# Gated cross-attention with a mixture of experts on one core: start addresses of the buffers in on-chip memory, and the first norm's transposes one step later

## The chip, the cores and the metric

The kernel runs on one core of a Trainium2 chip. The metric is the device time of one execution in microseconds (us), as the median of three runs. The engines are TensorE (PE for its matmuls, PEld for its weight loads), VectorE (DVE), ScalarE (ACT), GpSimd (POOL) and the queues that issue transfers (SP above all).

## The reference

x has the shape (32, 128, 128): batch b, position s, width d. Each position s has its own matrix, picked out of 32 by an index; a layer norm stands ahead of it, and ahead of a mixture of 15 experts with one shared expert.

```python
x = x + tanh(g_xattn[0]) * einsum('bsd,sod->bso', layernorm(x), ctx[itok])   # one matrix per position s
xt = layernorm(x)                                                            # n = 32*128 tokens
shared = relu(xt @ sW1 + sb1) @ sW2 + sb2
probs = softmax(xt @ router_W + router_b); top_p, top_i = top_k(probs, 3)    # cw: top_p at top_i, else 0
h  = relu(einsum('nd,edh->neh', xt, eW1) + eb1)                              # 15 experts, 128 -> 128 -> 128
ye = einsum('neh,ehd->ned', h, eW2) + eb2
x = x + tanh(g_ffn[0]) * (shared + einsum('ned,ne->nd', ye, cw))
```

## The kernel before

The 4096 tokens are cut into 8 blocks ("chunks" in the code, c = 0 to 7) of 512, which are 16 positions of 32 batch rows each. The main loop has 8 stages, one for each block, and a stage has 16 steps u = 0 to 15: u = 0 is the shared expert, u = 1 to 15 the routed ones. Every engine runs the same two loops over c and u in its own program; semaphores tie them together.

Each float32 operand of the experts' matmuls is split in two, a rounded part (`_hi`, type float32r) and the remainder (`_lo`), and a product takes three matmuls of 128 x 512. So a step of TensorE is six such matmuls: `first(c, u)` (L618, L619, L620) writes z of expert u, and `second(c, u - 5)` (L648, L649, L650) adds the output of the expert five steps back to `y_bank`. In the first five steps `second` still belongs to the block before. Between them VectorE makes t = max(z, -b1) times the gate (`scale`, L1200), ScalarE rounds it to `t_hi` (L914), and GpSimd or VectorE makes `t_lo` (L445, L1209).

What has to be done for later blocks is laid between these steps by tables of numbers, which `plan(c)` returns: while stage c runs, `B_USUAL` brings block c + 1 through its second norm's transposes, the router and the gates, and `A_USUAL` brings block c + 2 through its first norm, the cross attention and the second norm's statistics. `A_USUAL` is used in the stages 2 to 5. Within a step every engine does first its own part of the step and then what the tables set there, block c + 1 ahead of block c + 2.

The names that matter, with their lines:

- `xn`: the normed x of block c + 2 (ACT, L812). `transpose_xn` (PE, L498, key `transpose1`) turns it into `flip_bank`, `copy_xnT` (ACT, L834, key `copy1`) copies that to `xnT`, `cross` (PE, L536, key `cross`) multiplies `xnT` by the gathered matrices `ctx_of_pos` into `att_bank`, and `add_cross` (DVE, L1092, key `add`) adds the result to `x_sb`.
- `router` (PE, L575 and L577), then on DVE `shift_logits` (L1126 to L1139), on ACT `exps` (L857), on DVE `top_three` (L1144 to L1147), `sum_exps` (L1153, L1155) and `gates` (L1160 to L1173), then on PE `transpose_gates` (L594, step 9).
- `copy_y` (ACT, L884, at the end of step 3) frees `y_bank` when the block before is summed; `offsets_of` (PE, L673, step 5, between `first` and `second`) waits for it.
- `stats1` and `means1` (DVE, L1027 and L1035, in steps 3 and 4, table `LATE`): the statistics of block c + 3. They are there in the stages 2 to 4 alone.

Each buffer in on-chip memory is taken in the order of its `sb(...)` calls, which gives its start address. In the built program the first, `ident`, starts at byte 16,512 of each partition, 128 above a multiple of 512. With it `neg_ident`, `ctxT`, `w1_hi`, `w1_lo`, `w2_hi`, `w2_lo`, `w2_raw`, and, behind a run of small buffers and 640 unused bytes (`spacer`), `x_sb`, `xn`, `xn2`, `xnT`, `ctx_of_pos`, `x2_hi` and `x2_lo` start 128 above a multiple of 512. `gates_tok`, `gatesT`, `gatesT_parts`, `gates_all`, `t_all`, `t_hi`, `t_lo`, `y_sb` and `out_sb` start 384 above one. In `first` the weights `w1_*` are stationary and `x2_*` moves; in `second` the weights `w2_*` are stationary and `t_hi` or `t_lo` moves.

Of the kernel before, what the change touches and what calls it, by code (L numbers as in the profile page):

```python
# [5 lines left out]
F32R = mybir.dt.float32r  # L6
# [9 lines left out]
def gated_moe_block(nc, x, itok, ctx_w, g_xattn, g_ffn, router_W, router_b, sW1, sb1, sW2, sb2,  # L16
# [18 lines left out]
    T_SLOTS = 8  # L35
# [10 lines left out]
               norm2=12)  # L46
    LATE_4 = dict(stats1=4, means1=5, rsqrt1=5)
    LATE = dict(stats1=3, means1=4, rsqrt1=4)
    A_USUAL = dict(norm1=0, transpose1=3, copy1=3, cross=4, add=5, stats2=7, rsqrt2=9, norm2=10)
    B_USUAL = dict(transpose2=0, hi=0, lo=1, router=3, logits=4, exps=4, top3=5, sums=6, gates=7, transpose3=9,  # L50
                   copy3=8)
    Y_COPY = LAG - 2
# [1 line left out]
    def plan(c):  # L54
        if c == 0:
            return [(1, AB_1), (2, A_2)]
        if c == 1:
            return [(2, AB_2), (3, A_3), (4, LATE_4)]
        return [(c + 1, B_USUAL)] * (c + 1 < NCHUNK) + [(c + 2, A_USUAL)] * (c + 2 < NCHUNK) +\
            [(c + 3, LATE)] * (c + 3 < NCHUNK)  # L60
# [14 lines left out]
    BLOCK = 32  # L75
    PARTS_ROWS, GATE_ROWS = 2 * BLOCK + NE, 3 * BLOCK + NE
# [29 lines left out]
    with ctx:  # L106
        def sb(name, shape, dt=F32):
            return ctx.enter_context(nc.sbuf_tensor(name, shape, dt))
# [21 lines left out]
        b1T, neg_b1T = sb("b1T", [P, NE]), sb("neg_b1T", [P, NE])  # L130
        off_blocks = sb("off_blocks", [P, 3, BLOCK])
        selector = sb("selector", [PARTS_ROWS, NE], F32R)


        sb("spacer", [P, 160])

        NTILE = NCHUNK * TILES
        x_sb = sb("x_sb", [P, NTILE, D])
        xn = sb("xn", [P, TILES, D])
        xn2 = sb("xn2", [P, TILES, D])  # L140
        xnT = sb("xnT", [P, TILES, P])
        ctx_of_pos = [sb(f"ctx_of_pos{p}", [P, POS, P]) for p in range(2)]
        x2_hi = [sb(f"x2_hi{p}", [P, TOK], F32R) for p in range(2)]
        x2_lo = [sb(f"x2_lo{p}", [P, TOK], F32R) for p in range(2)]
        bn1, mean_var1 = sb("bn1", [P, NTILE, 6]), sb("mean_var1", [P, NTILE, 2])
        neg_mean1, neg_mean2 = sb("neg_mean1", [P, TILES]), sb("neg_mean2", [P, TILES])
        minus_half = sb("minus_half", [P, TILES])
        var_eps1, var_eps2 = sb("var_eps1", [P, NTILE]), sb("var_eps2", [P, TILES])
        rstd1, shift1 = sb("rstd1", [P, NTILE]), sb("shift1", [P, NTILE])
        bn2, mean_var2 = sb("bn2", [P, TILES, 6]), sb("mean_var2", [P, TILES, 2])  # L150
# [5 lines left out]
        kept = sb("kept", [P, TILES, E])  # L156
        struck = sb("struck", [P, TILES, EW])
        top8 = sb("top8", [P, TILES, 8])

        gates_tok = sb("gates_tok", [P, TILES, 4, BLOCK])  # L160
        gatesT = [sb(f"gatesT{p}", [GATE_ROWS, TOK]) for p in range(2)]
        gatesT_parts = [sb(f"gatesT_parts{p}", [PARTS_ROWS, TOK], F32R) for p in range(2)]
        gates_all = sb("gates_all", [P, E, TOK])

        t_all = sb("t_all", [P, T_SLOTS, TOK])
        t = [t_all[:, n, :] for n in range(T_SLOTS)]
        t_hi = [sb(f"t_hi{n}", [P, TOK], F32R) for n in range(T_SLOTS)]
        t_lo = [sb(f"t_lo{n}", [P, TOK], F32R) for n in range(T_SLOTS)]
        y_sb = sb("y_sb", [P, TOK])
        out_sb = [sb(f"out_sb{p}", [P, TILES, D]) for p in range(2)]  # L170
# [1185 lines left out]
```

## Time and profile before

| | |
|---|---|
| median of 3 runs | 246.11 us (245.66 to 247.3) |
| the profiled execution | 246.38 us, of which the span is 244.6 us |
| PE busy | 232.6 us, 95% of the span |
| DVE busy | 186.1 us, 76% |
| POOL busy | 161.4 us, 66% |
| ACT busy | 139.9 us, 57% |
| TensorE's granted clock | 0.992 of full speed, mean over the span |

The span leaves 1.8 us of the profiled execution outside. The matmuls of a row of the profile overlap (each is longer than the distance to the next), so TensorE's busy share is no measure of how near it is to its peak: the distance from start to start is. The share of busy time is a mean over stages; waits and their order are read in one stage.

### The profile page before, as it was taken

Reading aid. Unit: us, or ns where it says so; the run is one execution under the profiler, and the core shown is the slowest. Engines: PE = TensorE matmul, PEld = TensorE weight load, DVE = VectorE, ACT = ScalarE, POOL = GpSimd, SP = SyncE. Lnnn points to the kernel's source line nnn. Section 1 sums busy time; section 2 is a strip of 40 time slices with the busy share of each in tenths; the row PEclk is TensorE's granted clock in tenths of the full one; section 3 lists DMA queues with packets and bytes.
Section 4 is the critical chain, followed back from the end, with each engine's and each line's share of the span. In section 5 each row is a group of like instructions: output and inputs, shape, how many; then the busy total and the mean of one; then the engine's idle time right before and its main releaser. Section 6 shows DMA issues by size and latency. Waiting matters only on the chain.

```text
span 244.6 us, 4806 instructions
## 1 busy us (share of the span) xinstructions
PE 232.6 (95%) x1343; PEld 187.0 (76%) x1343; DVE 186.1 (76%) x528; ACT 139.9 (57%) x268; POOL 161.4 (66%) x178
## 2 busy tenths in 40 slices
PE   7779999999999999999999999999999999999993
PEld 7627678768878887788778878787878878887881
DVE  3675799887789689977898589976896798845661
ACT  1476867656844883478527773479447554554441
POOL 3222766868995866496847967497448775897840
PEclk9979999999999999999999999999999999999999
DMA  6995398429873499439914962298017901690101
GB/s 191 277 286 135 97 343 276 129 51 333 282 246 95 138 369 341 123 122 394 315 56 145 407 229 86 51 302 344 3 42 224 415 12 45 248 397 3 46 1 43
DMA packets 30684, 46.74 MB, mean 191 GB/s; under 512 B 4393, under 2 KB 23114, under 8 KB 28610
## 3 DMA queue, kind: packets, MB, share of 16 engines
q1 hardware_dynamic: 30080, 46.17, 56.4%
q10 hardware_dynamic: 578, 0.26, 0.5%
q8 instruction: 11, 0.18, 0.3%
q14 instruction: 15, 0.12, 0.2%
HBM read 36.73 MB, written 2.34 MB: 160 GB/s over the span
## 4 chain that ended last, share of the span: by engine, by line
PE 60%; DVE 15%; issue 8%; ACT 7%; POOL 5%; DMA 2%; ACTq 0%; DVEq 0%; POOLq 0%
PE z L618 8%; PE y_bank L648 8%; PE y_bank L650 8%; PE z L620 8%; PE y_bank L649 8%; PE z L619 8%; DVE t_all L1200 3%; POOL t_lo L445 2%; PE att_bank L536 2%; DVE gates_tok L1170 2%; ACT xn L812 2%; ACT t_hi L914 2%; PE flip_bank L498 2%; DMA x_sb<-in_x 2%; ACT xn L824 1%
## 5 line engine op out<-in xcount | busy, mean ns | idle before, releaser
L445 POOL TENSOR_TENSOR t_lo<-t_all,t_hi 128x512 fp32r<-128x512 f32 x97 | 127.4, 1327 | 47.3 <-ACT t_hi L914 47.0
L914 ACT ACTIVATE t_hi<-t_all 128x512 fp32r<-128x512 f32 x128 | 79.0, 627 | 70.8 <-DVE t_all L1200 69.3
L1200 DVE SCALAR_TENSOR_TENSOR t_all<-z,neg_b1T,gates_all 128x512 f32<-128x512 f32 x120 | 87.7, 743 | 21.4 <-PE z L620 18.5
L618 PE MATMUL z<-x_hi,w_hi 128*128 128x512 f32 x126 | 52.7, 418 | 0.2 <-ACT t_all L904 0.2
L648 PE MATMUL y_bank<-t_hi,w_hi 128*128 128x512 f32 x128 | 50.2, 392 | 0.0
L650 PE MATMUL y_bank<-t_lo,w_hi 128*128 128x512 f32 x128 | 50.0, 391 | 0.0
L649 PE MATMUL y_bank<-t_hi,w_lo 128*128 128x512 f32 x128 | 49.9, 390 | 0.0
L620 PE MATMUL z<-x_hi,w_lo 128*128 128x512 f32 x126 | 49.3, 391 | 0.0
L619 PE MATMUL z<-x_lo,w_hi 128*128 128x512 f32 x126 | 49.2, 391 | 0.0
L1209 DVE TENSOR_TENSOR t_lo<-t_all,t_hi 128x512 fp32r<-128x512 f32 x31 | 26.7, 861 | 9.7 <-ACT t_hi L914 9.7
L648 PEld LDWEIGHTS y_bank<-t_hi,w_hi 128*128 128x128 f32 x128 | 24.0, 188 | 5.5 <-ACT gates_all L889 0.4
L650 PEld LDWEIGHTS y_bank<-t_lo,w_hi 128*128 128x128 f32 x128 | 24.0, 188 | 5.3
L649 PEld LDWEIGHTS y_bank<-t_hi,w_lo 128*128 128x128 f32 x128 | 24.1, 188 | 5.3
L618 PEld LDWEIGHTS z<-x_hi,w_hi 128*128 128x128 f32 x126 | 23.7, 188 | 5.5 <-issue 1.8
L620 PEld LDWEIGHTS z<-x_hi,w_lo 128*128 128x128 f32 x126 | 23.7, 188 | 5.2
L619 PEld LDWEIGHTS z<-x_lo,w_hi 128*128 128x128 f32 x126 | 23.8, 189 | 3.5
L824 ACT ACTIVATE xn<-x_sb,shift,rstd 128x128 f32<-128x128 f32 x28 | 12.2, 484 | 6.0 <-POOL shift L426 6.0
L812 ACT ACTIVATE xn<-x_sb,shift,rstd 128x128 f32<-128x128 f32 x28 | 12.1, 482 | 1.5 <-POOL shift L406 1.5
L1113 DVE TENSOR_TENSOR x_lo<-flip_bank,x_hi 128x512 fp32r<-128x512 f32 x7 | 4.8, 690 | 6.2 <-ACT x_hi L853 6.2
L399 POOL TENSOR_TENSOR rstd<-var_eps,minus_half 128x4 f32<-128x4 f32 x8 | 8.7, 1082 | 0.7
L1027 DVE BATCH_NORM_STATS2 bn<-x_sb 128x6 f32<-128x128 f32 x32 | 6.9, 278 | 2.1 <-DMA x_sb<-in_x 2.1
L422 POOL TENSOR_TENSOR rstd<-var_eps,minus_half 128x4 f32<-128x4 f32 x7 | 7.3, 1040 | 0.6
(165 smaller groups left out, 266.2 us busy)
## 6 DMA issues: line engine op xcount, KB each, us to landing
gates_all<-gates_scratch SPq DMA_DIRECT2D x16, 1024.0 KB, 7.1
ctx_of_pos<-ctxT SPq DMA_DIRECT2D x112, 64.0 KB, 2.5
gates_all<-gates_scratch SPq DMA_DIRECT2D x14, 512.0 KB, 4.6
gates_all<-gates_scratch SPq DMA_DIRECT2D x8, 768.0 KB, 8.7
x_sb<-in_x SPq DMA_DIRECT2D x30, 64.0 KB, 2.1
out_dram<-out_sb SPq DMA_DIRECT2D x28, 64.0 KB, 1.7
gates_all<-in_ctx SPq DMA_DIRECT2D x3, 512.0 KB, 6.0
gates_all<-in_ctx SPq DMA_DIRECT2D x2, 256.0 KB, 7.9
```

What stands on the lines that cost most here:

```text
L445: pool.tensor_tensor(t_lo[n][:, :], t[n], t_hi[n][:, :].bitcast(F32), ALU.subtract).then_inc(t_lo_made_pool, 1)
L618: nc.tensor.matmul(zu, w1_hi[:, u, :], x2_hi[p][:, :], start=True, stop=False)
L619: nc.tensor.matmul(zu, w1_hi[:, u, :], x2_lo[p][:, :], start=False, stop=False)
L620: nc.tensor.matmul(zu, w1_lo[:, u, :], x2_hi[p][:, :], start=False, stop=True).then_inc(z_done, 1)
L648: nc.tensor.matmul(y_bank[:, :], w2_hi[:, u, :], t_hi[n][:, :], start=c == 0 and u == 0, stop=False)
L649: nc.tensor.matmul(y_bank[:, :], w2_lo[:, u, :], t_hi[n][:, :], start=False, stop=False)
L650: mm = nc.tensor.matmul(y_bank[:, :], w2_hi[:, u, :], t_lo[n][:, :], start=False, stop=ends)
L812: last = nc.scalar.activation(xn[:, i, :], x_sb[:, m, :], ACT.Identity, bias=shift1[:, m:m + 1], scale=rstd1[:, m:m + 1])
L824: last = nc.scalar.activation(xn2[:, i, :], x_sb[:, c * TILES + i, :], ACT.Identity, bias=shift2[:, i:i + 1], scale=rstd2[:, i:i + 1])
L914: nc.scalar.activation(t_hi[n][:, :], t[n], ACT.Copy).then_inc(t_hi_made, 1)
L1200: nc.vector.scalar_tensor_tensor(t[n], z[u % Z_BANKS][:, :], neg_b1T[:, u:u + 1], gates_all[:, u - 1, :], ALU.max, ALU.mult).then_inc(t_re ...
L1209: nc.vector.tensor_tensor(t_lo[n][:, :], t[n], t_hi[n][:, :].bitcast(F32), ALU.subtract).then_inc(t_lo_made_dve, 1)
```

## The change

The buffers are taken in another order, with 384 unused bytes ahead of them (`front`), and `spacer` is gone. `ident` then starts at byte 16,896, which is 33 times 512, and every buffer from `ident` to `out_sb` starts at a multiple of 512. `gates_tok`, `gatesT`, `gatesT_parts`, `gates_all`, `t_all`, `t_hi`, `t_lo`, `y_sb` and `out_sb` stand directly behind `x2_lo`; the small ones (`router_parts`, `selector`, `off_rows`, the indices, the biases, the statistics) stand last, at multiples of 32 bytes. No size, type or use of a buffer changes. In the table `A_USUAL` the keys `transpose1`, `copy1`, `cross` and `add` are each one higher.

```diff
-    A_USUAL = dict(norm1=0, transpose1=3, copy1=3, cross=4, add=5, stats2=7, rsqrt2=9, norm2=10)
+    A_USUAL = dict(norm1=0, transpose1=4, copy1=4, cross=5, add=6, stats2=7, rsqrt2=9, norm2=10)
...
+        sb("front", [P, 96])
+        NTILE = NCHUNK * TILES
         ident = sb("ident", [P, P])
...
         w2_raw = sb("w2_raw", [P, NE, D])
+        x_sb = sb("x_sb", [P, NTILE, D])
...
+        x2_hi = [sb(f"x2_hi{p}", [P, TOK], F32R) for p in range(2)]
+        x2_lo = [sb(f"x2_lo{p}", [P, TOK], F32R) for p in range(2)]
+        gates_tok = sb("gates_tok", [P, TILES, 4, BLOCK])
...
+        t_hi = [sb(f"t_hi{n}", [P, TOK], F32R) for n in range(T_SLOTS)]
+        t_lo = [sb(f"t_lo{n}", [P, TOK], F32R) for n in range(T_SLOTS)]
...
         router_parts = sb("router_parts", [P, 2, NE], F32R)
...
-        sb("spacer", [P, 160])
```

The lines of code below these stand two lower in the changed kernel (L618 is L616 there). The orders below are those of a stage with `A_USUAL`; a number behind a name is that of the buffer.

TensorE before, from the first norm's transposes (end of step 3) to the offsets (step 5):

```order
L498 MATMUL flip_bank<-ident,xn 128x128 x4
L618 MATMUL z0<-x2_hi0,w1_hi 128x512
L619 MATMUL z0<-x2_lo0,w1_hi 128x512
L620 MATMUL z0<-x2_hi0,w1_lo 128x512
L648 MATMUL y_bank<-t_hi7,w2_hi 128x512
L649 MATMUL y_bank<-t_hi7,w2_lo 128x512
L650 MATMUL y_bank<-t_lo7,w2_hi 128x512
L536 MATMUL att_bank<-ctx_of_pos0,xnT 32x128 x16
L618 MATMUL z1<-x2_hi0,w1_hi 128x512
L619 MATMUL z1<-x2_lo0,w1_hi 128x512
L620 MATMUL z1<-x2_hi0,w1_lo 128x512
L673 MATMUL y_bank<-gatesT_parts0,off_rows 128x512
```

TensorE after, from the end of step 4 to the beginning of step 6:

```order
L648 MATMUL y_bank<-t_lo7,w2_hi 128x512
L496 MATMUL flip_bank<-ident,xn 128x128 x4
L616 MATMUL z1<-x2_hi0,w1_hi 128x512
L617 MATMUL z1<-x2_lo0,w1_hi 128x512
L618 MATMUL z1<-x2_hi0,w1_lo 128x512
L671 MATMUL y_bank<-gatesT_parts0,off_rows 128x512
L646 MATMUL y_bank<-t_hi0,w2_hi 128x512
L647 MATMUL y_bank<-t_hi0,w2_lo 128x512
L648 MATMUL y_bank<-t_lo0,w2_hi 128x512
L534 MATMUL att_bank<-ctx_of_pos0,xnT 32x128 x16
L616 MATMUL z2<-x2_hi0,w1_hi 128x512
```

The transposes stand behind step 4 and no longer directly behind the router, and the cross attention stands ahead of the z of step 6 where it stood ahead of that of step 5.

ScalarE before, steps 3 to 5:

```order
L914 ACTIVATE t_hi3<-t_all 128x512
L834 ACTIVATE xnT<-flip_bank 128x512
L884 ACTIVATE y_sb<-y_bank 128x512
L914 ACTIVATE t_hi4<-t_all 128x512
L857 ACTIVATE exps_sb<-shifted 128x60
L914 ACTIVATE t_hi5<-t_all 128x512
```

ScalarE after, the same steps:

```order
L912 ACTIVATE t_hi3<-t_all 128x512
L882 ACTIVATE y_sb<-y_bank 128x512
L912 ACTIVATE t_hi4<-t_all 128x512
L855 ACTIVATE exps_sb<-shifted 128x60
L832 ACTIVATE xnT<-flip_bank 128x512
L912 ACTIVATE t_hi5<-t_all 128x512
```

The copy of `xnT` now stands behind the copy of y, the rounding of step 4 and the exponentials of block c + 1.

VectorE before, steps 5 to 7:

```order
L1200 SCALAR_TENSOR_TENSOR t_all<-z1,neg_b1T,gates_all 128x512
L1144 MEMSET top8 128x4x5
L1147 MATCH_REPLACE struck<-top8,logits 128x20 x4
L1092 SCALAR_TENSOR_TENSOR x_sb<-att_bank,scales,x_sb 128x512
L1200 SCALAR_TENSOR_TENSOR t_all<-z2,neg_b1T,gates_all 128x512
L1209 TENSOR_TENSOR t_lo5<-t_all,t_hi5 128x512
L1153 TENSOR_REDUCE exp_sum<-exps_sb 128x4
L1155 RECIPROCAL exp_sum_inv<-exp_sum 128x4
L1200 SCALAR_TENSOR_TENSOR t_all<-z3,neg_b1T,gates_all 128x512
```

VectorE after, the same steps:

```order
L1198 SCALAR_TENSOR_TENSOR t_all<-z1,neg_b1T,gates_all 128x512
L1142 MEMSET top8 128x4x5
L1145 MATCH_REPLACE struck<-top8,logits 128x20 x4
L1198 SCALAR_TENSOR_TENSOR t_all<-z2,neg_b1T,gates_all 128x512
L1207 TENSOR_TENSOR t_lo5<-t_all,t_hi5 128x512
L1151 TENSOR_REDUCE exp_sum<-exps_sb 128x4
L1153 RECIPROCAL exp_sum_inv<-exp_sum 128x4
L1090 SCALAR_TENSOR_TENSOR x_sb<-att_bank,scales,x_sb 128x512
L1198 SCALAR_TENSOR_TENSOR t_all<-z3,neg_b1T,gates_all 128x512
```

The addition of the cross attention moved from ahead of the scaling of step 6 to ahead of that of step 7. GpSimd's and SP's orders are unchanged.

## Rows read from the trace of the kernel before

**Rows 1.** Windows, stages 3 and 4: us; busy by engine (instructions), PEclk, DMA share, GB/s.

```profile
111.80:138.40 26.60, 26.38 (x155) 21.39 (x154) 22.49 (x62) 15.87 (x33) 19.21 (x20) 1.00 0.68 246
138.40:165.00 26.60, 26.32 (x155) 21.38 (x154) 22.12 (x62) 15.90 (x33) 19.18 (x20) 1.00 0.57 187
```

**Rows 2.** Timeline of PE, stage 7: start, length, line, operation; eight steps apart.

```profile
206.44 0.39 PE L618 MATMUL z<-x_hi,w_hi 128*128 128x512 f32 x1
...
217.32 0.39 PE L618 MATMUL z<-x_hi,w_hi 128*128 128x512 f32 x1
```

**Rows 3.** Timeline of PE, stage 4: four transposes, and one step behind them.

```profile
136.72 0.60 PE L556 MATMUL flip_bank<-ident,xn 128*128 128x128 f32 x4
...
137.39 0.39 PE L619 MATMUL z<-x_lo,w_hi 128*128 128x512 f32 x1
...
138.78 0.39 PE L619 MATMUL z<-x_lo,w_hi 128*128 128x512 f32 x1
```

**Rows 4.** Timeline of PE, stage 4, from the router to step 6.

```profile
141.98 0.26 PE L577 MATMUL small_bank<-router_parts,x_lo 128*128 128x16 f32 x1
142.40 0.63 PE L498 MATMUL flip_bank<-ident,xn 128*128 128x128 f32 x4 [0.16 <-ACT xn L812]
142.78 0.47 PE L618 MATMUL z<-x_hi,w_hi 128*128 128x512 f32 x1
...
144.01 0.40 PE L650 MATMUL y_bank<-t_lo,w_hi 128*128 128x512 f32 x1
144.34 1.08 PE L536 MATMUL att_bank<-ctx_of_pos,xnT 128*32 128x128 f32 x32
145.35 0.50 PE L618 MATMUL z<-x_hi,w_hi 128*128 128x512 f32 x1
...
146.15 0.39 PE L673 MATMUL y_bank<-gatesT_parts,off_rows 80*128 80x512 f32 x1
...
147.08 0.40 PE L618 MATMUL z<-x_hi,w_hi 128*128 128x512 f32 x1
```

**Rows 5.** Timeline of ACT, the same stretch.

```profile
141.39 0.87 ACT L812 ACTIVATE xn<-x_sb,shift,rstd 128x128 f32<-128x128 f32 x2
...
143.44 0.58 ACT L834 ACTIVATE xnT<-flip_bank 128x512 f32<-128x512 f32 x1
144.45 0.60 ACT L884 ACTIVATE y_sb<-y_bank 128x512 f32<-128x512 f32 x1 [0.42 <-PE y_bank L650]
144.94 0.62 ACT L914 ACTIVATE t_hi<-t_all 128x512 fp32r<-128x512 f32 x1
145.61 0.25 ACT L857 ACTIVATE exps_sb<-shifted 128x60 f32<-128x60 f32 x1
```

**Rows 6.** Timeline of DVE, the same stretch and on to step 7.

```profile
142.79 0.86 DVE L1027 BATCH_NORM_STATS2 bn<-x_sb 128x6 f32<-128x128 f32 x4
143.75 0.75 DVE L1200 SCALAR_TENSOR_TENSOR t_all<-z,neg_b1T,gates_all 128x512 f32<-128x512 f32 x1
...
145.35 0.22 DVE L1139 TENSOR_TENSOR shifted<-logits,top 128x60 f32<-128x60 f32 x1
...
147.77 0.74 DVE L1092 SCALAR_TENSOR_TENSOR x_sb<-att_bank,scales,x_sb 128x512 f32<-128x512 f32 x1
148.43 0.74 DVE L1200 SCALAR_TENSOR_TENSOR t_all<-z,neg_b1T,gates_all 128x512 f32<-128x512 f32 x1
...
150.04 0.75 DVE L1200 SCALAR_TENSOR_TENSOR t_all<-z,neg_b1T,gates_all 128x512 f32<-128x512 f32 x1
```

**Rows 7.** Timeline of PE's weight loads, stage 4: the gates' transposes, step 9.

```profile
153.27 0.40 PEld L594 LDWEIGHTS att_bank<-ident,gates_tok 128*112 128x112 f32 x4 [0.54 <-DVE gates_tok L1173]
```

**Rows 8.** Timeline of DVE, stage 5: the scalings of steps 4 and 6.

```profile
170.35 0.75 DVE L1200 SCALAR_TENSOR_TENSOR t_all<-z,neg_b1T,gates_all 128x512 f32<-128x512 f32 x1 [0.89 <-PE z L620]
...
175.03 0.74 DVE L1200 SCALAR_TENSOR_TENSOR t_all<-z,neg_b1T,gates_all 128x512 f32<-128x512 f32 x1
```

**Rows 9.** Waits over the whole span: who for whom, us in total, times, longest.

```profile
PEld z L483 <- DMA gates_all<-in_ctx: 1.4, 1, 1.4
```

More of the change, by code:

```diff
@@ L123, in gated_moe_block @@
         w2_raw = sb("w2_raw", [P, NE, D])
+        x_sb = sb("x_sb", [P, NTILE, D])
+        xn = sb("xn", [P, TILES, D])
+        xn2 = sb("xn2", [P, TILES, D])
+        xnT = sb("xnT", [P, TILES, P])
+        ctx_of_pos = [sb(f"ctx_of_pos{p}", [P, POS, P]) for p in range(2)]
+        x2_hi = [sb(f"x2_hi{p}", [P, TOK], F32R) for p in range(2)]
+        x2_lo = [sb(f"x2_lo{p}", [P, TOK], F32R) for p in range(2)]
+        gates_tok = sb("gates_tok", [P, TILES, 4, BLOCK])
+        gatesT = [sb(f"gatesT{p}", [GATE_ROWS, TOK]) for p in range(2)]
+        gatesT_parts = [sb(f"gatesT_parts{p}", [PARTS_ROWS, TOK], F32R) for p in range(2)]
+        gates_all = sb("gates_all", [P, E, TOK])
+        t_all = sb("t_all", [P, T_SLOTS, TOK])
+        t = [t_all[:, n, :] for n in range(T_SLOTS)]
+        t_hi = [sb(f"t_hi{n}", [P, TOK], F32R) for n in range(T_SLOTS)]
+        t_lo = [sb(f"t_lo{n}", [P, TOK], F32R) for n in range(T_SLOTS)]
+        y_sb = sb("y_sb", [P, TOK])
+        out_sb = [sb(f"out_sb{p}", [P, TILES, D]) for p in range(2)]
         router_parts = sb("router_parts", [P, 2, NE], F32R)
@@ L132, in gated_moe_block @@
         selector = sb("selector", [PARTS_ROWS, NE], F32R)
-        sb("spacer", [P, 160])
[L137 to L144, printed above, removed]
         bn1, mean_var1 = sb("bn1", [P, NTILE, 6]), sb("mean_var1", [P, NTILE, 2])
@@ L158, in gated_moe_block @@
         top8 = sb("top8", [P, TILES, 8])
[L160 to L170, printed above, removed]
         early = gates_all[:, :, :].rearrange("p e c -> p (e c)")
```

## The prediction

> **What bounds the kernel now.** I read first the windows of two whole stages, then the timelines of TensorE, ScalarE and VectorE in one of them. A stage in the middle takes 26.60 us, and TensorE is busy in all but 0.2 to 0.3 of it, at the full clock of 2.4 GHz, while VectorE is busy for 22.1 to 22.5 us, GpSimd for 19.2 and ScalarE for 15.9 [rows 1]. So TensorE bounds the stage in the mean, and two things can move the time: the distance from matmul to matmul, and the places where TensorE waits.
>
> The distance: in a long stretch with nothing but the experts' matmuls, eight steps take 217.32 - 206.44 = 10.88 us [rows 2]. That is 48 matmuls, 226.7 ns each, or 544 cycles of 2.4 GHz for 512 columns. So 32 cycles, 13.3 ns, are lost on each. Behind transposes it is more for a step: 1.39 us for six, 232 ns each [rows 3].
>
> The places: in stage 4 TensorE ends the router at 141.98 + 0.11 = 142.09 and starts the first norm's transposes at 142.40, held by ScalarE's `xn` for 0.3 us [rows 4]. In step 9 it waits for the gates [rows 7]. VectorE works nearly without a gap from step 3 to step 7 [rows 6], so although TensorE is the busier of the two, the gates' time in step 9 is set by VectorE's chain. The change touches just this chain.
>
> **The change, first part: the addresses.** Some 768 matmuls (8 stages, 16 steps, 6 each) read operands that now start at multiples of 512 and started 128 or 384 above one. No row shows an operand of TensorE at a multiple of 512, so the cost has to be bounded. From above: the loss of 32 cycles may go, 13.3 ns on each. From below: the locked rhythm of 226.7 ns may be lost, and every step would run as the one behind transposes does, 232 ns, 5 ns more on each [rows 2, 3]. I take nothing, for two reasons. First, in the stretch of rows 2 both kinds of step take the same: in `first` stationary and moving operand both start 128 above a multiple, in `second` they start 128 and 384 above. If the distance between the two start addresses counted, or how far above a multiple the moving one starts, the two kinds should differ. Unless what counts repeats every 256 bytes; then the distance is nought in both kinds before, and nought after. Second, four transposes of 128 columns, whose operands start 128 above a multiple too, take 142.78 - 142.40 = 0.38 us from their start to that of the next matmul [rows 4]. At full float32, two cycles a column, the three distances between them are 256 cycles or 107 ns each, 0.32 in all, which leaves 0.06 for the passage and nothing that looks like a price for the start address. What is lost seems to belong to float32r at one column a cycle. Of this I am not sure, and the gain is the first rival below.
>
> The Trainium skill, "TensorE: Matmul & The Clock Gate", section "Back-to-back issue gap", has 512 / 2.4 + 2.5, about 216 ns, for a warm matmul of 512 columns. The trace disagrees: 226.7 ns. By the page's figure 11 ns of each matmul might be won.
>
> The other engines and the transfers: VectorE's, ScalarE's and GpSimd's instructions keep their shapes, and no row gives a reason for another length; zero. The transfers no longer start at odd multiples of 128. Only the loads at the start hold TensorE, once, 1.4 us [rows 9]; the gathers and the spreads of gates land under other work. A few hundredths of those 1.4 us either way; I take zero, and up to 0.4 us of gain into the range.
>
> **The change, second part: one step later.** It acts in the stages 2 to 5. I follow stage 4 in the time of before.
>
> TensorE: it no longer waits behind the router, so step 4 starts at 142.09 instead of 142.78. Six matmuls behind small ones take 142.78 to 144.24 (the last starts at 144.01) [rows 4], so they end at 143.56; the transposes take 142.78 - 142.40 = 0.38 and `first` of step 5 starts at 143.94, against 145.35 before. The offsets follow 146.15 - 145.35 = 0.80 later, at 144.74. They need the copy of y, which starts 0.44 behind the last matmul of step 4 (144.01 to 144.45) and takes 0.60 [rows 4, 5]: now 143.33 + 0.44 + 0.60 = 144.37, so it stays covered, by 0.37 us; without that cover it would cost what is missing. From the offsets to step 6 it is 147.08 - 146.15 = 0.93, so the cross attention could start at 145.67, and with the 0.10 us that its start costs in rows 4 (144.34 against 144.24), at 145.77.
>
> It can't, since `xnT` is late. ScalarE now copies it behind the exponentials of block c + 1, and these wait for VectorE: the scaling of step 4 follows the statistics (142.79 + 0.86 = 143.65, start 143.75) and the logits end at 145.35 + 0.22 = 145.57 [rows 6], exponentials from 145.61 [rows 5]. Of this only 0.08 us goes, as the z of step 4 comes sooner and the statistics then set the start. So: exponentials 145.53 to 145.78, `xnT` until about 146.33 (0.58 long, start overlapped by a few hundredths as elsewhere in rows 5), and the cross attention 0.15 later, a hand-over like that of `xn` [rows 4], at 146.48. TensorE waits 0.7 us there. The cross attention takes 145.35 - 144.34 = 1.01, so step 6 starts at 147.49 against 147.08 before: 0.41 later, with the 0.3 at the router already won.
>
> VectorE: the z of step 6 ends 0.41 later, at 147.08 + 0.41 + 0.85 = 148.34, and its scaling starts about when it did, 148.43 [rows 6]. But the addition of 0.74 us (0.66 from start to start, 147.77 to 148.43) used to fill the time ahead of that scaling. Now VectorE is idle there, and the addition stands behind the sums, ahead of the scaling of step 7, which moves from 150.04 to 150.70. Everything behind it to the gates moves by 0.66. TensorE waited for the gates already (the weight loads wait 0.54, about half of which is the usual distance from a load to the matmul ahead of it) [rows 7]; it comes 0.41 later and the gates 0.66 later, so it goes on 0.66 later. Behind that the stage is TensorE's alone and nothing gives the 0.66 back.
>
> Stage 3 is as long as stage 4 [rows 1] and has the same work, and stage 2 too. Stage 5 has no statistics of a block c + 3, so there VectorE waits 0.89 for the z of step 4 [rows 8]. That z comes 142.78 - 142.09 = 0.69 sooner now, if the router's wait there is as in rows 4, and with it the logits, the exponentials and `xnT`. So the cross attention, and step 6 behind it, stand 0.6 sooner than the same chain gave in stage 4. The scaling of step 6, at 175.03 before [rows 8] and right behind the addition, starts about 0.6 sooner too, which pays for the addition behind it: 0 to 0.1 us.
>
> The sum: addresses 0; stages 2, 3 and 4 3 x 0.66 = 1.98; stage 5 0.05; together 2.0 us. The profiled execution of 246.38 us (244.6 of span, 1.8 around it) becomes 248.4, and the median of 246.11 becomes **248.1 us**. Edges of the second part: if the gates' wait is not moved in full, TensorE's own 0.41 remains in three stages, 1.2 us; if `xnT` is another 0.3 late and VectorE passes it on in all four stages, 3.6.
>
> **Rivals.** One: **the lost cycles go.** If a start at a multiple of 512 takes away the 32 cycles, a matmul takes no less than 213.3 ns; of the 13.3 I take 12, since some of a loss mostly stays. It counts only where TensorE sets the pace. In the stages 2 to 4 the stretch from z of step 0 to the gates is VectorE's chain, so 7 steps of 16 gain; in stage 5 about 10, in 6 and 7 all, in 0 and 1, with their waits, about half. That is 3 x 42 + 60 + 192 + 96 = 474 matmuls, 5.7 us. With the 2.0 of the second part: 242.4 us; if half the cycles go, 245. For it: the loss is exact and the same everywhere, as from a fixed cause. Against it: the two reasons above. By the figure on that page of the Trainium skill, 11 ns, it would be 242.9.
>
> Two: **the later step is free.** If ScalarE gets at the exponentials early enough, because the logits end before 145.0, the cross attention starts unhindered and VectorE has its addition in time: then 0.3 us of router wait goes in three stages and one more change between small and large matmuls (0.38 + 0.09) comes, and it is 246.0 us. Against it: VectorE has no gap from 142.79 to 145.57 [rows 6].
>
> Three, on the other side by more: **the rhythm breaks.** The 544 cycles are a rhythm between weight loads and moving reads, and it is lost or is a worse one from addresses that all fall on the same place: 5 ns on 768 matmuls, 3.8 us less what waits take in, 3.4, and the second part's 2.0: 251.5 us. It decides from 2 ns on.
>
> **How the numbers follow.** Chances: forecast 0.40, lost cycles 0.31, free step 0.17, broken rhythm 0.12. The forecast's own range is 246.9 to 249.7. The range of 8 in 10 reaches from 241.8 (rival one with its whole 13.3 ns) to 250.5, which leaves out most of the broken rhythm and the best tail of rival one. About 1%, 2.5 us, is what a measurement of this kernel tells from no change. Faster by more (under 243.65): three quarters of rival one, 0.23. Slower by more (over 248.57): a third of the forecast and nearly all of rival three, 0.25. Within: 0.52.
>
> **What would show it.** After the change: 226.7 ns between the matmuls of a stretch like rows 2 (213 to 218: rival one; 230 or more: rival three). No wait of TensorE behind the router in the stages 3 to 5. A wait of about 0.7 us ahead of the cross attention in the stages 2 to 4, put down to `xnT`, ending 0.15 behind its copy, and `xnT` behind the exponentials. VectorE idle for over 1 us ahead of the scaling of step 6. The gates' transposes 0.66 us later in the stage, and stages 2 to 4 of 27.2 us instead of 26.6. The prediction is wrong if the distance of the matmuls moves by 2 ns or more, or if the logits end sooner than VectorE's rows let them.

## The result, and the profile of the changed kernel

The changed kernel takes 244.87 us in the median of 20 runs (243.42 to 247.84), the kernel before 245.94 us in 20 (245.05 to 247.36). The ratio is 0.994, with a 95% interval of 0.9918 to 0.9962: about 1.5 us faster, between 0.9 and 2.0. The prediction had 2.0 us slower. The time lies within its range, on the other side of no change.

The profiled execution of after took 243.44 us, its span 241.6, 3.0 less than before. Windows of the stages 3 and 4, each from the first z of step 1 to the next, with the columns of [rows 1]:

```profile
109.15:135.24 26.09, 26.09 (x157) 21.41 (x155) 20.59 (x61) 15.89 (x32) 19.27 (x21) 1.00 0.74 267
135.24:161.30 26.06, 26.06 (x157) 21.40 (x155) 20.71 (x61) 15.88 (x32) 19.25 (x21) 1.00 0.58 201
```

Against [rows 1] a stage is 0.5 us shorter, TensorE's busy time equals the window, and VectorE is busy for 1.4 to 1.9 us less, for the same work: its instructions got shorter. Cut the same way, the stages 2 to 5 were 26.34, 26.61, 26.61 and 26.61 us and are now 26.13, 26.09, 26.06 and 26.08: 1.81 us in all. Stage 1, which the table does not touch, went the other way, from 26.78 to 27.05 (it lies between 26.4 and 27.8 in the profiles of the other kernels below). From the beginning of stage 1 to the last z of the loop it is 177.25 us before and 175.69 after, 1.56 less, which is what the medians show.

Timeline of PE, stage 7, for [rows 2]:

```profile
206.23 0.39 PE L616 MATMUL z<-x_hi,w_hi 128*128 128x512 f32 x1
...
217.11 0.39 PE L616 MATMUL z<-x_hi,w_hi 128*128 128x512 f32 x1
```

Again 10.88 us for 48 matmuls, 226.7 ns each: the distance has not moved.

Timeline of PE, stage 4, for [rows 4] and [rows 7]:

```profile
140.12 0.26 PE L575 MATMUL small_bank<-router_parts,x_lo 128*128 128x16 f32 x1
140.24 0.48 PE L616 MATMUL z<-x_hi,w_hi 128*128 128x512 f32 x1
...
143.53 0.39 PE L648 MATMUL y_bank<-t_lo,w_hi 128*128 128x512 f32 x1
143.87 1.08 PE L534 MATMUL att_bank<-ctx_of_pos,xnT 128*32 128x128 f32 x32
144.88 0.50 PE L616 MATMUL z<-x_hi,w_hi 128*128 128x512 f32 x1
...
150.71 0.39 PE L648 MATMUL y_bank<-t_lo,w_hi 128*128 128x512 f32 x1
150.94 0.60 PE L592 MATMUL att_bank<-ident,gates_tok 128*112 128x128 f32 x4
```

The z of step 4 follows 0.12 behind the router's last matmul; the router's wait is gone. The cross attention follows the matmul ahead of it at 0.34, as it did before (0.33, [rows 4]): no wait for `xnT`. The gates' transposes follow at 0.23. Before, it was 0.50:

```profile
152.77 0.39 PE L650 MATMUL y_bank<-t_lo,w_hi 128*128 128x512 f32 x1
...
153.27 0.65 PE L594 MATMUL att_bank<-ident,gates_tok 128*112 128x128 f32 x4
```

Timeline of DVE, stage 4, for [rows 6], with the first of block c + 1's work ahead:

```profile
137.37 0.69 DVE L1111 TENSOR_TENSOR x_lo<-flip_bank,x_hi 128x512 fp32r<-128x512 f32 x1 [0.41 <-ACT x_hi L851]
...
141.22 0.75 DVE L1198 SCALAR_TENSOR_TENSOR t_all<-z,neg_b1T,gates_all 128x512 f32<-128x512 f32 x1 [0.43 <-PE z L618]
...
142.82 0.22 DVE L1137 TENSOR_TENSOR shifted<-logits,top 128x60 f32<-128x60 f32 x1
...
145.88 0.75 DVE L1198 SCALAR_TENSOR_TENSOR t_all<-z,neg_b1T,gates_all 128x512 f32<-128x512 f32 x1 [1.16 <-PE z L618]
...
147.49 0.74 DVE L1090 SCALAR_TENSOR_TENSOR x_sb<-att_bank,scales,x_sb 128x512 f32<-128x512 f32 x1
148.14 0.74 DVE L1198 SCALAR_TENSOR_TENSOR t_all<-z,neg_b1T,gates_all 128x512 f32<-128x512 f32 x1
148.80 0.21 DVE L1158 SCALAR_TENSOR_TENSOR kept<-struck,exps_sb 128x60 f32<-128x60 f32 x1
149.30 0.29 DVE L1168 CAST gates_tok<-gates_tok 128x60 fp32r<-128x60 f32 x2
```

The addition (L1090) stands ahead of step 7's scaling, and VectorE is idle 1.16 us ahead of that of step 6, both as forecast. The last two rows are gate instructions: `kept`, the first of them, and the casts that round the gates. The same before, stage 4, timeline of DVE:

```profile
140.23 0.69 DVE L1113 TENSOR_TENSOR x_lo<-flip_bank,x_hi 128x512 fp32r<-128x512 f32 x1 [1.43 <-ACT x_hi L853]
...
150.71 0.58 DVE L1160 SCALAR_TENSOR_TENSOR kept<-struck,exps_sb 128x60 f32<-128x60 f32 x1
...
151.58 1.39 DVE L1170 CAST gates_tok<-gates_tok 128x60 fp32r<-128x60 f32 x2
```

The same `kept` takes 0.58 us before and 0.21 after; the same two casts of 60 elements take 1.39 and 0.29. What ran beside them, timeline of POOL, before:

```profile
149.91 1.30 POOL L445 TENSOR_TENSOR t_lo<-t_all,t_hi 128x512 fp32r<-128x512 f32 x1 [0.69 <-ACT t_hi L914]
151.54 1.28 POOL L445 TENSOR_TENSOR t_lo<-t_all,t_hi 128x512 fp32r<-128x512 f32 x1 [0.32 <-ACT t_hi L914]
```

and after:

```profile
147.37 1.30 POOL L443 TENSOR_TENSOR t_lo<-t_all,t_hi 128x512 fp32r<-128x512 f32 x1 [0.69 <-ACT t_hi L912]
149.62 1.37 POOL L443 TENSOR_TENSOR t_lo<-t_all,t_hi 128x512 fp32r<-128x512 f32 x1 [0.95 <-ACT t_hi L912]
```

Before, `kept` starts at 150.71, inside GpSimd's subtraction, and ends at 151.29, just behind it (149.91 + 1.30 = 151.21). The casts start at 151.58, 0.04 behind the start of the next subtraction, and end at 152.97 for its 152.82. After, all of them lie between 148.67 and 149.62, in GpSimd's gap. So the addition costs 0.66 us of delay there and brings back (0.58 - 0.21) + (1.39 - 0.29) = 1.47 us.

Counted from the stage's first z of step 1 (137.08 before, 135.24 after), `kept` has not moved: 13.63 and 13.56 us. What moved is GpSimd's subtraction, from 12.83 to 12.13. It hangs on the scaling of step 6, which is no longer behind the addition and starts at 10.64 where it started at 11.35.

The Trainium skill, "SBUF — State Buffer", section "Who interferes with whom", has a VectorE instruction with two inputs in SBUF contend with a GpSimd instruction that reads SBUF, and a copy or cast in its two-port form and GpSimd shut each other out, the later one until the earlier has ended. The trace agrees: the two-input `kept` is stretched from 0.21 to 0.58, and the casts, which start just behind the subtraction, end only when it does.

What VectorE saves in step 7 shows in the next stage. It goes there by way of the second norm: VectorE's statistics behind the gates, GpSimd's `shift`, ScalarE's `xn2` (`xn` in the profile, which leaves the number out). The first row of this norm, timeline of ACT at the end of stage 3, before and then after:

```profile
132.52 0.88 ACT L824 ACTIVATE xn<-x_sb,shift,rstd 128x128 f32<-128x128 f32 x2 [1.25 <-POOL shift L426]
```

```profile
129.68 0.88 ACT L822 ACTIVATE xn<-x_sb,shift,rstd 128x128 f32<-128x128 f32 x2 [1.25 <-POOL shift L424]
```

Behind that stage's first z of step 1 (110.47 and 109.15) this is 22.05 and 20.53, 1.5 us sooner in a stage that is 0.5 shorter. So the next stage has it 1.0 sooner: `x_lo`, held by ScalarE's `x_hi` both times, starts 140.23 - 137.08 = 3.15 us behind the stage's first z of step 1 before, and 137.37 - 135.24 = 2.13 after. The statistics of the first norm are 1.0 sooner too (142.79 before, 139.93 after). Of this 0.7 reaches the scaling of step 4 (143.75 and 141.22), since there VectorE now waits for the z, and the logits, which end at 8.49 and 7.80 behind the same z. That is enough for the exponentials, the copy of `xnT` and the cross attention to be in time. Timeline of ACT, stage 4, for [rows 5]:

```profile
141.91 0.60 ACT L882 ACTIVATE y_sb<-y_bank 128x512 f32<-128x512 f32 x1 [1.23 <-PE y_bank L648]
142.40 0.62 ACT L912 ACTIVATE t_hi<-t_all 128x512 fp32r<-128x512 f32 x1
143.07 0.26 ACT L855 ACTIVATE exps_sb<-shifted 128x60 f32<-128x60 f32 x1
143.23 0.58 ACT L832 ACTIVATE xnT<-flip_bank 128x512 f32<-128x512 f32 x1
```

The order on ScalarE is as forecast, `xnT` behind the exponentials. But it ends at 143.81, and TensorE asks for it at 143.87.

One part of the 3.0 us between the two spans is not the change's. Windows at the start, columns of [rows 1], before and then after:

```profile
16.00:19.20 3.20, 3.20 (x13) 1.41 (x8) 2.59 (x15) 1.77 (x4) 1.46 (x2) 0.57 1.22 294
```

```profile
16.00:19.20 3.20, 3.20 (x17) 1.81 (x14) 2.63 (x15) 1.86 (x4) 1.45 (x2) 1.00 1.02 305
```

The granted clock is at its lower level, 1.2 GHz, for most of this window before (15.4 to 18.8 us), and at 2.4 GHz after. In block 0 the first z of step 2 starts at 23.89 before and 22.50 after, 1.39 us. In the profiles of the twelve kernels below the lower level is there in e4, e6, e8 and e12 and absent in the others, so it occurs with either layout of the buffers and with either table. It comes and goes from one execution to another: over the 20 executions of the changed kernel the mean clock lies between 0.988 and 1.0, and 3.4 us at half speed make 0.993. The medians of many runs carry a share of it on both sides.

The last column of such windows shows what the addresses do change. From 16 to 18 us the loads at the start move 340 to 346 GB/s in the five profiles with the changed addresses (after, e2, e6, e7, e8) and 290 to 297 in the nine others, and they end about 1 us sooner. Whether the starts or the new order of the buffers do it is open; moving all starts by 32 bytes (e12) leaves it at 291. It wins no time that can be told from no change (e2).

### The profile page after: what moved, and what is told of

It is laid out like the page before. It is cut to its first block, busy times and chain, and to the rows that moved or that the text cites. A ratio compares the mean times of both kernels' runs of the same rounds, so it can differ in the third digit from the quotient of the medians.

```text
span 241.6 us, 4806 instructions
## 1 busy us (share of the span) xinstructions
PE 230.8 (96%) x1343; PEld 187.3 (78%) x1343; DVE 179.3 (74%) x528; ACT 139.6 (58%) x268; POOL 161.5 (67%) x178
## 4 chain that ended last, share of the span: by engine, by line
PE 78%; DMA 6%; DVE 5%; ACT 4%; issue 3%; POOL 2%; SPq 1%; DVEq 0%; POOLq 0%; ACTq 0%
PE z L616 11%; PE y_bank L648 11%; PE y_bank L646 11%; PE y_bank L647 11%; PE z L618 10%; PE z L617 10%; DMA gates_all<-in_ctx 3%; DMA gates_all<-gates_scratch 2%; PE att_bank L534 2%; DVE t_all L1198 2%; PE flip_bank L554 1%; PE flip_bank L496 1%; PE small_bank L678 1%; ACT xn L822 1%; PE att_bank L592 1%
## 5 line engine op out<-in xcount | busy, mean ns | idle before, releaser
L616 PE MATMUL z<-x_hi,w_hi 128*128 128x512 f32 x126 | 53.0, 420 | 0.2 <-ACT t_all L902 0.2
L618 PE MATMUL z<-x_hi,w_lo 128*128 128x512 f32 x126 | 49.4, 392 | 0.0
L1207 DVE TENSOR_TENSOR t_lo<-t_all,t_hi 128x512 fp32r<-128x512 f32 x31 | 26.1, 842 | 5.7 <-ACT t_hi L912 5.7
L647 PEld LDWEIGHTS y_bank<-t_hi,w_lo 128*128 128x128 f32 x128 | 24.1, 188 | 5.3
L616 PEld LDWEIGHTS z<-x_hi,w_hi 128*128 128x128 f32 x126 | 23.7, 188 | 5.3 <-issue 2.0
L618 PEld LDWEIGHTS z<-x_hi,w_lo 128*128 128x128 f32 x126 | 23.7, 188 | 5.2
L882 ACT ACTIVATE y_sb<-y_bank 128x512 f32<-128x512 f32 x7 | 4.2, 594 | 6.1 <-PE y_bank L648 6.1
```

The lines of the kernel that those rows point to most:

```text
L616: nc.tensor.matmul(zu, w1_hi[:, u, :], x2_hi[p][:, :], start=True, stop=False)
L618: nc.tensor.matmul(zu, w1_lo[:, u, :], x2_hi[p][:, :], start=False, stop=True).then_inc(z_done, 1)
L647: nc.tensor.matmul(y_bank[:, :], w2_lo[:, u, :], t_hi[n][:, :], start=False, stop=False)
L1207: nc.vector.tensor_tensor(t_lo[n][:, :], t[n], t_hi[n][:, :].bitcast(F32), ALU.subtract).then_inc(t_lo_made_dve, 1)
```

## The experiments

All kernels compute the whole reference. Ratios are to the kernel before on the same chip. "Stages" are the lengths of the stages 2 to 5, cut as above; `kept` and the casts are those of stage 4 where no other is named.

**e1: the step shift alone**, addresses as before.

```diff
-    A_USUAL = dict(norm1=0, transpose1=3, copy1=3, cross=4, add=5, ...
+    A_USUAL = dict(norm1=0, transpose1=4, copy1=4, cross=5, add=6, ...
```

> The addresses of before, the four table entries one higher. Theory port: in the kernel before, VectorE's gate instructions of step 7 (kept and the two casts) took 0.58 and 1.40 us because GpSimd's subtraction ran beside them; the later addition puts them into GpSimd's gap, 0.21 and 0.29 us, so the stages 2 to 5 shrink from 26.6 to about 26.1 us without any change of addresses: ratio 0.992 to 0.996 to the kernel before. Theory addresses: the gain came from the start addresses and this run is at 1.000 or above, up to 1.008, as first forecast. Theory router wait: 0.3 us in three stages only, ratio 0.996 to 0.998, with the gate instructions as long as before.

245.14 us, ratio 0.9934 (0.9903 to 0.9965). Stages 26.83, 26.09, 26.09, 26.08. Windows, stage 4, and timeline of DVE:

```profile
135.76:161.85 26.09, 26.09 (x156) 21.41 (x155) 20.71 (x61) 15.93 (x32) 19.29 (x21) 1.00 0.59 200
```

```profile
149.34 0.21 DVE L1160 SCALAR_TENSOR_TENSOR kept<-struck,exps_sb 128x60 f32<-128x60 f32 x1
149.84 0.29 DVE L1170 CAST gates_tok<-gates_tok 128x60 fp32r<-128x60 f32 x2
```

The whole gain is there without the addresses. Stage 2 is longer than in after, and there the forecast wait shows, on PE's timeline:

```profile
92.23 1.08 PE L536 MATMUL att_bank<-ctx_of_pos,xnT 128*32 128x128 f32 x32 [0.56 <-ACT xnT L834]
```

In stage 2 VectorE's first scaling waits for a transfer (`gates_all`), until 85.64 here, 2.79 us behind the stage's first z of step 1, so that VectorE is still late. In after the same wait ends at 2.10. From stage 3 on there is no such wait in e1.

**e2: the addresses alone**, `A_USUAL` of before in the changed kernel.

```diff
-    A_USUAL = dict(norm1=0, transpose1=4, copy1=4, cross=5, add=6, ...
+    A_USUAL = dict(norm1=0, transpose1=3, copy1=3, cross=4, add=5, ...
```

> The addresses of the changed kernel, the table entries of before. Theory port: stages of 26.6 us, kept 0.58 and casts 1.40 us, the router's and the gates' waits of TensorE as before, 226.7 ns from matmul to matmul: ratio 0.999 to 1.001. Theory addresses: 0.994, with stages of 26.1 us.

246.2 us, ratio 0.9997 (0.9968 to 1.0026). Stages 26.36, 26.60, 26.60, 26.59. Windows, stage 4, and timeline of DVE:

```profile
136.16:162.76 26.60, 26.36 (x157) 21.40 (x155) 22.14 (x63) 15.89 (x31) 19.18 (x21) 1.00 0.55 186
```

```profile
149.78 0.57 DVE L1158 SCALAR_TENSOR_TENSOR kept<-struck,exps_sb 128x60 f32<-128x60 f32 x1
150.65 1.40 DVE L1168 CAST gates_tok<-gates_tok 128x60 fp32r<-128x60 f32 x2
```

The stage of before with all its marks. The addresses of the change are worth nothing; the interval excludes more than about 0.3% either way.

**e3: only the addition later** (`add=6`, the rest of before).

```diff
-... copy1=3, cross=4, add=5, ...
+... copy1=3, cross=4, add=6, ...
```

> The kernel before, only add=6 for add=5: VectorE's order is that of the changed kernel, TensorE's and ScalarE's are those of before. Theory port: kept and casts are short if the addition's 0.66 us alone moves them into GpSimd's gap; TensorE's wait for the gates goes, the router's wait of 0.3 us stays unless VectorE is then early enough for it too; stages of 26.1 to 26.4 us, ratio 0.994 to 0.998. Theory router wait: 1.000, since the router's wait is untouched. My first reading (a later addition delays the gates by 0.66 us): 1.003 to 1.008.

245.42 us, ratio 0.9953 (0.9924 to 0.9982). Stages 26.32, 26.62, 26.27, 26.06. Timeline of DVE, stage 3:

```profile
123.58 0.29 DVE L1170 CAST gates_tok<-gates_tok 128x60 fp32r<-128x60 f32 x2
123.91 1.35 DVE L1173 TENSOR_TENSOR gates_tok<-gates_tok 128x60 fp32r<-128x60 f32 x1
```

The addition alone moves the casts into the gap. In stage 3 it is the instruction behind them (0.22 us otherwise) that meets GpSimd, and the stage is no shorter. In the stages 4 and 5 it takes 0.22, but what stage 3 lost still counts in stage 4: `x_lo` starts 3.11 us behind the first z of step 1 there, and 2.60 in stage 5, which then takes 26.06. So TensorE's and ScalarE's part of the shift is not needed for the full gain of a stage. Which one meets GpSimd is a matter of some 0.1 us.

**e4: transposes, copy and cross attention later, the addition where it was.**

```diff
-... transpose1=3, copy1=3, cross=4, add=5, ...
+... transpose1=4, copy1=4, cross=5, add=5, ...
```

> The kernel before with the transposes, the copy and the cross attention a step later but add=5, so that VectorE waits in step 5 for the cross attention of the same step. TensorE's and ScalarE's order are those of the changed kernel, VectorE's is that of before. Theory port: what counts is when the gate instructions meet GpSimd's; VectorE's addition now starts when the cross attention ends, ahead of the scaling of step 6, so the gates come some 0.1 to 0.3 us later than before and may fall either way: ratio 0.994 if they are short, 1.000 if long. Theory router wait: 0.996 to 0.998 whatever their length.

246.11 us, ratio 0.9969 (0.994 to 0.9999). Stages 26.92, 26.36, 26.38, 26.38. Timelines of PE and of DVE, stage 4:

```profile
147.31 1.08 PE L536 MATMUL att_bank<-ctx_of_pos,xnT 128*32 128x128 f32 x32 [0.24 <-ACT xnT L834]
```

```profile
148.45 0.75 DVE L1092 SCALAR_TENSOR_TENSOR x_sb<-att_bank,scales,x_sb 128x512 f32<-128x512 f32 x1 [0.30 <-PE att_bank L536]
...
151.81 0.37 DVE L1160 SCALAR_TENSOR_TENSOR kept<-struck,exps_sb 128x60 f32<-128x60 f32 x1
...
152.80 1.20 DVE L1173 TENSOR_TENSOR gates_tok<-gates_tok 128x60 fp32r<-128x60 f32 x1
```

Here the wait of the prediction exists: the cross attention for `xnT`, 0.24 us. It comes when VectorE is late from the stage before, which it is while one gate instruction (L1173, 1.20 us) still meets GpSimd. The stages 3 to 5 are 0.2 us shorter than before all the same: TensorE waits neither behind the router nor for the gates, and this wait takes back part of it.

**e5, e6 and e9: more work on VectorE.** Three statistics instructions that nobody reads, 0.65 us in all, about what the addition takes, behind the sums of step 6 in the stages 2 to 5. e5 adds them to before, with their buffer ahead of `gates_tok`; e9 is the same with the buffer behind all others; e6 adds them to after.

```diff
                 sum_exps(f)
+                if 2 <= c <= 5:
+                    for i in range(3):
+                        nc.vector.bn_stats(filler[:, 3 * (c - 2) + i, :], x_sb[:, c * TILES + i, :])
```

> The kernel before, with work added: in the stages 2 to 5 VectorE does three more bn_stats of 128x128 (some 0.65 us) behind the sums of step 6, into an unused buffer. Its gates come 0.65 us later and nothing else changes its order. Theory port: kept and the casts fall into GpSimd's gap and take about 0.21 and 0.38 instead of 0.58 and 1.47 us, which pays for the filler twice; TensorE's wait for the gates (0.22 to 0.27 us in each of the four stages) goes, and perhaps the router's wait with it. So a kernel with more work is faster: stages of 26.1 to 26.4 us, ratio 0.994 to 0.998. Theory order (the gain is TensorE's, from the transposes standing elsewhere): the filler is pure cost, gates 0.65 us later, stages of 27.2 us, ratio 1.007 to 1.011.

> The changed kernel with the same filler in the same place. Its gates, now in GpSimd's gap, are pushed by 0.65 us towards the next subtraction. Theory port: the casts meet it and take over 1 us, TensorE waits for the gates 0.5 us or more in each of the stages 2 to 5, stages of 26.5 to 26.8 us: ratio to the kernel before 0.999 to 1.004, so the filler costs here what it wins in the kernel before. Theory order: TensorE has no wait for the gates in the changed kernel, they stand over 0.8 us ahead of it, so the filler is hidden: ratio 0.994.

> The run before filler again, but its unused buffer of 288 bytes stands behind all others. In the run before filler it stood ahead of the gates' and t buffers and moved these from 384 to 160 above a multiple of 512, and its matmuls settled at 231 ns instead of 226.7. Theory port with an address effect: the matmuls are back at 226.7 ns, TensorE's waits for xn and the gates stay away, stages of 26.05 to 26.15 us, ratio 0.992 to 0.996 with the filler in. Theory port alone (231 ns is the filler's doing): stages of 26.3 us again, ratio 0.998.

e5: 245.99 us, ratio 0.9985 (0.9955 to 1.0015), stages 26.31, 26.29, 26.29, 26.30, casts 0.29, no waits; but its matmuls stand 231 ns apart, since the new buffer of 288 bytes moved `t_hi` and `t_lo` (e10). e9: 244.22 us, ratio 0.9905 (0.9872 to 0.9938), stages 26.31, 26.08, 26.17, 26.08, matmuls 226.7 ns apart. Timelines of DVE and of POOL in e9, stage 4:

```profile
149.39 0.65 DVE L1321 BATCH_NORM_STATS2 filler<-x_sb 128x6 f32<-128x128 f32 x3
...
150.61 0.22 DVE L1161 SCALAR_TENSOR_TENSOR kept<-struck,exps_sb 128x60 f32<-128x60 f32 x1
...
151.12 0.29 DVE L1171 CAST gates_tok<-gates_tok 128x60 fp32r<-128x60 f32 x2
```

```profile
149.27 1.29 POOL L446 TENSOR_TENSOR t_lo<-t_all,t_hi 128x512 fp32r<-128x512 f32 x1 [0.68 <-ACT t_hi L915]
151.44 1.37 POOL L446 TENSOR_TENSOR t_lo<-t_all,t_hi 128x512 fp32r<-128x512 f32 x1 [0.88 <-ACT t_hi L915]
```

Nothing of before was moved, only work added, and the kernel is about 2.3 us faster (1.5 to 3.2; the stages 2 to 5 of the profile give 1.5): `kept` and the casts fall between 150.56 and 151.44. It is the plainest evidence for the mechanism. e6: 245.06 us, ratio 0.9953 (0.9922 to 0.9983), stages 26.11, 26.27, 26.23, 26.24. My expectation missed: the casts stayed at 0.29. GpSimd's next subtraction hangs, through ScalarE's rounding, on step 7's scaling, which the filler delays as well, so the gap moves with the gates. Such a delay ahead of step 7's scaling can't push them out of it. But VectorE is later in its stage by the filler (`x_lo` 2.71 us behind the first z of step 1, against 2.13), and most of the 0.2 us by which a stage is longer than in after stands where the prediction had its wait: the cross attention starts 0.47 behind the matmul ahead of it, against 0.34.

**e7: the changed kernel, with ten transposes of `ident` into `y_bank` ahead of the first cross attention.**

```diff
+            keep_awake(10, y_bank)
             cross_first(0)
```

> The changed kernel with ten more transposes of the identity ahead of the first cross attention, where TensorE waits 1.5 us. In the profile before the granted clock is half from 15.4 to 18.8 us, in that after it is full there, and the two profiles are 1.4 us apart by that alone; no line of the change touches this place. Theory chance: it is drawn anew in each execution, both kernels have it in part of their runs, and more work in the gap makes it rarer: median 0.3 to 0.9 us below the changed kernel's, ratio 0.990 to 0.993, and a smaller spread of the runs. Theory addresses: the addresses have removed it already, the ten transposes change nothing, ratio 0.994.

243.45 us in 6 runs (242.92 to 244.89), ratio 0.9886 (0.9839 to 0.9933), the fastest of all. Its profile has the clock at 2.4 GHz up to 240 us. Its interval overlaps that of after (0.9918 to 0.9962), so that it beats before is shown and that it beats after is likely, not shown.

**e8: the changed kernel, second norm earlier in stage 1** (`AB_2`, the table of the stage ahead).

```diff
-    AB_2 = dict(...
+    AB_2 = dict(norm2=0, ...
```

> The changed kernel with norm2=0 for norm2=1 in the table AB_2: in stage 1 ScalarE norms block 2 ahead of the rounding of step 1, which waits for VectorE and this for a transfer of gates (1.95 us). TensorE waits 0.56 us for it at the end of step 4 in the changed kernel. Expected: that wait goes, 0.4 to 0.6 us less, ratio 0.991 to 0.993, unless the phase of VectorE and GpSimd that it shifts costs it again (theory port allows both: 0.990 to 0.996).

245.02 us, ratio 0.9937 (0.9909 to 0.9965). The stretch it aims at shrinks from 23.10 to 22.53 us, and the next grows from 20.58 to 21.40: given back at once.

**e10, e11, e12: the kernel before with unused bytes.** e10 puts 288 bytes ahead of `gates_tok`, e11 64 bytes, so `t_hi` and `t_lo` start 160 and 448 above a multiple of 512 while `w2_*` stays at 128. e12 puts 32 bytes ahead of everything: all starts are odd multiples of 32 and all distances are kept.

```diff
+        sb("gap", [P, 72])      # e10; e11 has [P, 16]
         gates_tok = sb("gates_tok", [P, TILES, 4, BLOCK])
...
+        sb("front", [P, 8])     # e12
         ident = sb("ident", [P, P])
```

> The kernel before with 288 unused bytes ahead of gates_tok and nothing else: gates, t, y and out buffers start 160 above a multiple of 512. Theory address effect: matmuls at 231 ns in the stretches of experts alone, 4.4 ns on most of 768: 2.5 to 3.4 us slower where TensorE sets the pace, ratio 1.006 to 1.013. Otherwise 1.000.

> The kernel before with 64 unused bytes ahead of gates_tok: the same buffers start 448 above a multiple of 512. If starts at multiples of 64 are as good as those at 128 and more, 226.7 ns and ratio 1.000; if it takes multiples of 128, 229 to 232 ns and 1.006 to 1.013.

> The kernel before with 32 unused bytes ahead of all buffers: all of TensorE's operands start 32 further, 160 and 416 above a multiple of 512, with their distances kept. If the distance between the stationary and the moving operand counts, 226.7 ns and 1.000; if the start itself has to be a multiple of 64 or 128, both kinds of step are slow, 231 ns or more, and the ratio is 1.010 to 1.020.

Timelines of PE, stage 7, of e10, e11 and e12, four steps apart in the first two and three in the last:

```profile
207.11 0.40 PE L619 MATMUL z<-x_hi,w_hi 128*128 128x512 f32 x1
...
212.65 0.40 PE L619 MATMUL z<-x_hi,w_hi 128*128 128x512 f32 x1
```

```profile
207.07 0.39 PE L619 MATMUL z<-x_hi,w_hi 128*128 128x512 f32 x1
...
212.66 0.40 PE L619 MATMUL z<-x_hi,w_hi 128*128 128x512 f32 x1
```

```profile
207.41 0.39 PE L619 MATMUL z<-x_hi,w_hi 128*128 128x512 f32 x1
...
211.49 0.39 PE L619 MATMUL z<-x_hi,w_hi 128*128 128x512 f32 x1
```

That is 5.54 / 24 = 231, 5.59 / 24 = 233 and 4.08 / 18 = 227 ns. The slower pace is the same in both kinds of step, though only `t_hi` and `t_lo` stand differently to the weights; the loads of weights run beside the matmul ahead, so the pairs that meet need not be those of one matmul. The times: 247.31 us, ratio 1.0035 (1.0003 to 1.0068); 248.11 us, 1.007 (1.0035 to 1.0106); 246.08 us, 0.9977 (0.9948 to 1.0006). In e10 the stages 3 to 5 stay at 26.6 us although every step of TensorE is longer: there it was not TensorE that set the pace. So e10 lost less than was expected (0.6% to 1.3%), e11's ratio lies in the expected range, and e12 is as expected if the distance between the operands counts.

## Why the prediction was wrong

**The addresses: held.** Worth nothing (e2), 226.7 ns as before. Of the two reasons given, the proviso behind the first turned out to be nearer the mark: the common start does not count (e12), how the operands' starts stand to each other does (e10, e11), and between stationary and moving operand that was 0 or 256 modulo 512 before and 0 after. Rivals one (213 to 218 ns) and three (230 or more) both fell; three's rhythm exists, and e10 and e11 break it, but this change does not.

The prediction set the 226.7 ns against 216 ns of the Trainium skill, "TensorE: Matmul & The Clock Gate", section "Back-to-back issue gap". That section has the 216 for a matmul by itself; for a stream of weight loads and matmuls of 512 columns it has about 131 ns, and the trace is further from that.

For the transfers it took zero, and for the time this held, though the loads at the start are faster, as shown above.

**The order of events: held in part.** No wait behind the router, ScalarE's order, VectorE idle for over 1 us ahead of step 6's scaling and the addition behind the sums: all there.

**"`xnT` is late, TensorE waits 0.7 us": failed.** It rested on "of this only 0.08 us goes", that is, on VectorE's place in the stage as [rows 6] have it. In steady state VectorE's place is set by the end of the stage before. The statistics ahead of step 4's scaling come 1.0 us sooner, so they don't set its start; the z does, 0.7 sooner. The logits end 0.7 sooner, and `xnT` 0.06 ahead of need. As a rule for a late VectorE the step was sound, and three kernels with this order on TensorE show it in stage 4:

| | `x_lo` behind the first z of step 1 | cross attention behind the matmul ahead |
|---|---|---|
| after | 2.13 us | 0.34 us |
| e6 | 2.71 | 0.47 |
| e4 | 2.85 | 0.64 |

With VectorE at the 3.15 of before, an estimate from e4 is 0.3 + (3.15 - 2.85) = 0.6 us of waiting, near the forecast 0.7; no run has this order and that place. In stage 2 of e1, with VectorE held by a transfer, the wait was 0.56 us.

**"Everything behind it to the gates moves by 0.66": failed, and it is the root of the other.** I moved the gate instructions by 0.66 and kept their durations, which I never looked at. A row of 1.39 us for two casts of 60 elements, in a kernel where 60-element instructions take 0.22, was in the trace, and it is a contention price that holds for one phase only. Moved by 0.66 they take 1.47 less, which alone makes the gates 0.8 sooner and not 0.66 later; with the 0.7 that VectorE is early by then, the last gate instruction starts 14.39 us behind the stage's first z of step 1 (149.63), where it started at 15.92 (153.00).

**The sum.** Forecast: 3 x 0.66 + 0.05 = 2.0 us lost. Measured: the wait at the router (0.3) and the rest of the wait for the gates (0.50 - 0.23 = 0.27) both go in each of the stages 3 to 5, 0.5 us each, with 0.2 in stage 2: 1.8 us by the traces, less the 0.3 by which stage 1 happened to be longer, and 0.9 to 2.0 by the ratio. The prediction counted stage 2 as a stage like 3 and 4; it was 26.34 us and had no wait at the router. That the time lies in the stated range is luck: the range reaches below the forecast's own 246.9 for rival one's sake, and none of rival one's cycles went. With half of them it gave 245, nearest in number, by a mechanism that was absent.

Rival two (246.0) is nearest in mechanism. It freed the router's wait, and its condition, logits before 145.0, was met: in the time of before they end at 144.88. It was argued away by the same fixed rows, and it had no gates' wait to win. Its own terms, 3 x 0.3 won and 0.09 lost in each of four stages, make 245.6 and not 246.0.

Whether a part of TensorE's busy time is cheaper still can't be told: after the change the stage is 26.06 to 26.09 us of TensorE without a wait, and the passages between large and small matmuls are all that is left in it. Outside these stages the price is still paid: in stage 6 of the changed kernel the last gate instruction (L1171) takes 1.20 us instead of 0.22.

## What to carry to other kernels

A duration in the trace is not a property of the instruction alone. Before an edit that shifts VectorE's work by some tenths of a microsecond, compare each small instruction with others of its shape; those that were several times too long here all lay beside a GpSimd instruction, and the shift can change its price by more than the delay. And in a loop in steady state, ask what the end of a stage gives to the start of the next before taking an engine's place as fixed.

## What the runs showed of the hardware

- VectorE beside GpSimd's 1.3 us subtraction: casts of 60 elements (two) 0.29 to 1.39 us, `kept` 0.21 to 0.58, the tensor-tensor L1173 0.22 to 1.35. More work on VectorE (0.65 us) made the kernel 0.6% to 1.3% faster (e9).
- Matmuls of 512 float32r columns, each with its own weights, stand 226.7 ns apart when weights and moving operands differ in their start addresses by 0 or 256 modulo 512, with all three offsets of the whole layout that were run (before, after, e12). With `t_hi` and `t_lo` moved so that they differ from `w2_*` by 32 (e10) it is 231 ns for all matmuls, with 320 (e11) 233 ns. Which pair of reads meets is open, and no other distances were tried.
- Loads at the start, 16 to 18 us: 340 to 346 GB/s with the changed layout (five profiles), 290 to 297 with the others (nine profiles).
- The lower clock of 1.2 GHz for 3.4 us at the start costs about 1.4 us: the first z of step 2 in block 0 starts at 23.9 to 24.1 us in the five profiles that have it and at 22.3 to 23.0 in the nine others. It is there in some executions of one and the same kernel and not in others.
